# A decoder's attention stack: squares by halves, four rotation products, two sets of scaled rotary tables

**Profiler page.** How to read it: one execution, slowest core, us unless ns; L and a number is a source line. 1 busy time by engine, 2 the same in 40 slices (tenths; PEclk the granted TensorE clock), 3 DMA queues, 4 the chain that set the end, 5 groups by cost and what they waited for, 6 DMA issues and landing times. The chain is left out here.

```text
span 1332.3 us, 25833 instructions
## 1 busy us (share of the span) xinstructions
PE 1143.7 (86%) x9541; PEld 716.3 (54%) x9636; DVE 951.0 (71%) x1207; ACT 834.3 (63%) x1260; POOL 671.2 (50%) x522
## 2 busy tenths in 40 slices
PE   7787879998656898998988998899989989899975
PEld 2222347776224665656555655656555655566541
DVE  2798957776646787877877787867877786877733
ACT  4553446665354667776776767676767667676834
POOL 1555524443326665755655465755555555645510
PEclk9888969999878999999999999999999999999987
DMA  3000035100203443445334442444333532434310
GB/s 108 1 0 0 1 49 198 48 24 1 95 1 79 128 111 77 108 103 132 80 92 105 116 111 72 110 115 121 78 92 102 134 96 69 108 91 110 87 46 16
DMA packets 75507, 107.08 MB, mean 80 GB/s; under 512 B 25347, under 2 KB 31938, under 8 KB 75002
## 3 DMA queue, kind: packets, MB, share of 16 engines
q1 hardware_dynamic: 75386, 105.47, 30.3%
HBM read 30.89 MB, written 0.59 MB: 24 GB/s over the span
## 5 line engine op out<-in xcount | busy, mean ns | idle before, releaser
L1673 POOL TENSOR_TENSOR st_sq_sum<-h 128x512 f32<-128x512 f32 x96 | 130.1, 1355 | 201.4 <-ACT h L1426 201.4
L1677 POOL TENSOR_TENSOR mo_w<-mo_w,x 128x512 f32<-128x512 f32 x96 | 122.3, 1274 | 154.0 <-DVE mo_w L1546 154.0
L1426 ACT ACTIVATE h<-banks 128x1024 f32<-128x1024 f32 x96 | 98.3, 1024 | 144.1 <-PE banks L1270 143.8
L1610 DVE TENSOR_REDUCE st_mx<-banks 128x8 f32<-128x512 f32 x96 | 66.4, 692 | 165.6 <-PE banks L1307 165.2
L1278 PE MATMUL banks<-st_sq_sum,head_ones 128*128 128x512 f32 x192 | 106.6, 637 | 47.9 <-POOL st_sq_sum L1673 46.6
L1556 DVE SCALAR_TENSOR_TENSOR st_turned<-st_rn,mo_w 128x1024 f32<-128x1024 f32 x96 | 124.3, 1295 | 5.9 <-POOL mo_w L1678 5.5
L1545 DVE TENSOR_TENSOR x<-banks,st_scaled 128x1024 f32<-128x1024 f32 x96 | 117.0, 1218 | 15.4 <-ACT h L1426 14.0
L1290 PEld LDWEIGHTS banks<-st_wv,stream 128*128 128x128 f32 x768 | 100.7, 192 | 49.7 <-issue 49.3
L1678 POOL TENSOR_TENSOR mo_w<-mo_w,x 128x512 f32<-128x512 f32 x96 | 122.5, 1276 | 0.0
L1307 PE MATMUL banks<-st_k_blocks,st_qT 128*32 128x128 f32 x3072 | 105.5, 279 | 16.9 <-DMA st_k_blocks<-st_turned 16.9
L1331 PEld LDWEIGHTS banks<-st_p_blocks,st_vs 128*64 128x64 f32 x1536 | 77.8, 137 | 74.2 <-issue 72.9
(11 more groups left out here) (230 smaller groups left out, 2629.2 us busy)
## 6 DMA issues: line engine op xcount, KB each, us to landing
st_qT<-st_turned SPq DMA_DIRECT2D x192, 128.0 KB, 2.4
st_k_blocks<-st_turned SPq DMA_DIRECT2D x384, 64.0 KB, 2.0
st_vs<-st_vn SPq DMA_DIRECT2D x96, 192.0 KB, 2.5
st_w_raw<-in_w_qk SPq DMA_DIRECT2D x12, 512.0 KB, 4.7
st_vs<-st_vn SPq DMA_DIRECT2D x96, 48.0 KB, 2.1
mo_w_all<-gate_rows SPq DMA_DIRECT2D x1, 3072.0 KB, 12.9
st_wv<-in_w_v SPq DMA_DIRECT2D x12, 256.0 KB, 3.0
st_wo<-in_wo SPq DMA_DIRECT2D x12, 256.0 KB, 3.1
```

Of the source, the lines that this page charges most:

```text
L1673: nc.gpsimd.tensor_tensor(sq_sum[:], sq[:, 0, :], sq[:, 1, :], ALU.add).then_inc(sq_summed.sem, 1)
L1677: nc.gpsimd.tensor_tensor(cos_part[:, which, 0, :], cos_part[:, which, 0, :], sin_part[:, 1, :], ALU.subtract).then_inc(add_done.sem, 1)
```

**Timings so far.**

| | before |
|---|---|
| median of three runs | 1338.29 us |
| profiled execution | 1334.07 us |
| span in the profile | 1332.3 us |
| TensorE busy | 1143.7 us (86%) |
| VectorE busy | 951.0 us (71%) |
| ScalarE busy | 834.3 us (63%) |
| GpSimd busy | 671.2 us (50%) |
| TensorE busy, 300 to 1330 us | 891.0 us of 1030, mean granted clock 0.96 |

**Reference program.**

```python
q = l2norm(q) * qs;  k = l2norm(k) * ksc
q = q * cos * scale + rotate_half(q) * sin * scale      # rotate_half(x) = [-x2, x1]
k = k * cos / scale + rotate_half(k) * sin / scale
out = local_attention(q, k, v)                          # windows of 32, each sees 64 keys
x = out @ Wo + x
x = ffn_layer(shift_tokens(x), ...) + x                 # layer norm, gated GELU, hidden 341
```

**Patch.** The square becomes two instructions, each of which waits for its own bank only. The two rotation products of 1024 columns become four of 512, in an order in which GpSimd's subtraction can start after the first two and its addition after the other two; the projection of the next unit may overwrite a bank once both products from it are done. The tables get a second set, so that the next layer's are scaled in steps 4 to 7, one instruction a step, instead of steps 11 and 12. To make room, three temporary buffers of the FFN move into places that earlier stages no longer use.

```diff
-            last.then_inc(qk_done.sem, 1)
+                last.then_inc(qk_done.sem, 1)          # once for each part
...
-            if product_done.any(s.turn, 2 * h):
-                pe.wait_ge(*product_done.at(s.turn, 2 * h))
             for part in range(2):
+                if product_done.any(s.turn, 4 * h + part - 1):
+                    pe.wait_ge(*product_done.at(s.turn, 4 * h + part - 1))
...
         def square(s, h):
-            ac.wait_ge(*qk_done.at(s.turn, h + 1))
             if sq_summed.any(s.turn, h):
                 ac.wait_ge(*sq_summed.at(s.turn, h))
-            A(sq[:], QK_BANKS, ACT.Square).then_inc(sq_done.sem, 1)
+            for part in range(2):
+                ac.wait_ge(*qk_done.at(s.turn, 2 * h + part + 1))
+                A(sq[:, part, :], ps[:, part, :], ACT.Square).then_inc(sq_done.sem, 1)
...
         def rotate(s, h):
-            dv.wait_ge(*sq_done.at(s.turn, h + 1))
+            table = scaled[:, (s.turn + h // 16) % 2, which]
+            dv.wait_ge(*sq_done.at(s.turn, 2 * h + 1))
             dv.wait_ge(*scaled_done.at(s.turn, 4 * (h // 16) + 2 * which + 2))
+            v.tensor_tensor(cos_part[:, which, 0, :], ps[:, 0, :], table[:, 0, 0, :], ALU.mult).then_inc(product_done.sem, 1)
+            dv.wait_ge(*sq_done.at(s.turn, 2 * h + 2))
+            if add_done.any(s.turn, 2 * h - 1):
+                dv.wait_ge(*add_done.at(s.turn, 2 * h - 1))
+            v.tensor_tensor(sin_part[:, 1, :], ps[:, 1, :], table[:, 1, 1, :], ALU.mult).then_inc(product_done.sem, 1)
             if add_done.any(s.turn, 2 * h):
                 dv.wait_ge(*add_done.at(s.turn, 2 * h))
-            v.tensor_tensor(sin_part[:], QK_BANKS, scaled[:, which, 1], ALU.mult).then_inc(product_done.sem, 1)
-            v.tensor_tensor(cos_part[:, which], QK_BANKS, scaled[:, which, 0], ALU.mult).then_inc(product_done.sem, 1)
+            v.tensor_tensor(sin_part[:, 0, :], ps[:, 0, :], table[:, 1, 0, :], ALU.mult).then_inc(product_done.sem, 1)
+            v.tensor_tensor(cos_part[:, which, 1, :], ps[:, 1, :], table[:, 0, 1, :], ALU.mult).then_inc(product_done.sem, 1)
...
                if s.unit(h):                                          # GpSimd
-                    pool.wait_ge(*sq_done.at(s.turn, h + 1))
+                    pool.wait_ge(*sq_done.at(s.turn, 2 * h + 2))
...
-                    pool.wait_ge(*product_done.at(s.turn, 2 * h + 2))
+                    pool.wait_ge(*product_done.at(s.turn, 4 * h + 2))
                     nc.gpsimd.tensor_tensor(cos_part[:, which, 0, :], cos_part[:, which, 0, :], sin_part[:, 1, :], ALU.subtract).then_inc(add_done.sem, 1)
+                    pool.wait_ge(*product_done.at(s.turn, 4 * h + 4))
                     nc.gpsimd.tensor_tensor(cos_part[:, which, 1, :], cos_part[:, which, 1, :], sin_part[:, 0, :], ALU.add).then_inc(add_done.sem, 1)
...
+                if 4 <= t < 8 and not s.last:                           # ScalarE
+                    scale_table(s, (t - 4) // 2, t % 2, 1)
...
-                if t in (11, 12) and not s.last:
-                    ac.wait_ge(*product_done.at(s.turn, 2 * (t + 4)))
-                    scale_table(s, t - 11, 1)
```

More of the change, by code:

```diff
@@ L578, in _ @@
         pe.wait_ge(cross.line_in.sem, 32)
-        nc.tensor.matmul(ps[0:HEADS, 7, :], cross.rel[:], cross.onehot[:, 0:512], start=True, stop=True).then_inc(cross.line_done.sem, 1)
-        nc.tensor.matmul(ps[0:HEADS, 5, 0:SPAN - 512], cross.rel[:], cross.onehot[:, 512:SPAN], start=True, stop=True).then_inc(cross.line_done.sem, 1)
+        nc.tensor.matmul(ps[0:HEADS, 7, :], cross.rel[:], cross.onehot[0:BUCKETS, 0:512], start=True, stop=True).then_inc(cross.line_done.sem, 1)
+        nc.tensor.matmul(ps[0:HEADS, 5, 0:SPAN - 512], cross.rel[:], cross.onehot[0:BUCKETS, 512:SPAN], start=True, stop=True).then_inc(cross.line_done.sem, 1)
         def product(out, weight, e, j, high, low, start, stop):
@@ L657, in _ @@
         ac.wait_ge(cross.line_done.sem, 2)
-        A(cross.line[:, 0:512], ps[0:HEADS, 7, :], ACT.Copy).then_inc(cross.line_copied.sem, 1)
-        A(cross.line[:, 512:SPAN], ps[0:HEADS, 5, 0:SPAN - 512], ACT.Copy).then_inc(cross.line_copied.sem, 1)
+        A(cross.line[0:HEADS, 0:512], ps[0:HEADS, 7, :], ACT.Copy).then_inc(cross.line_copied.sem, 1)
+        A(cross.line[0:HEADS, 512:SPAN], ps[0:HEADS, 5, 0:SPAN - 512], ACT.Copy).then_inc(cross.line_copied.sem, 1)
         nc.scalar.preload_act_table_set("silu_and_others")
@@ L828, in __init__ @@
         self.place["bias"] = sb("bias", [P, 4, HEADS, KEYS])
-        self.rel, self.onehot, self.line = sb("rel", [BUCKETS, HEADS]), sb("onehot", [BUCKETS, SPAN]), sb("line", [HEADS, SPAN])
+        self.rel, self.onehot, self.line = sb("rel", [BUCKETS, HEADS]), sb("onehot", [P, SPAN]), sb("line", [P, SPAN])
         self.loaded, self.line_in, self.line_done, self.line_copied, self.line_out, self.bias_in = (flow(n) for n in (
@@ L834, in load @@
         sp.dma_start(self.rel[:], d["rel"]).then_inc(self.line_in.sem, 16)
-        sp.dma_start(self.onehot[:], d["onehot"]).then_inc(self.line_in.sem, 16)
+        sp.dma_start(self.onehot[0:BUCKETS], d["onehot"]).then_inc(self.line_in.sem, 16)
         for name, src, _ in self.LOADS:
@@ L842, in spread_bias @@
         sp.wait_ge(self.line_copied.sem, 2)
-        sp.dma_start(d["line"], self.line[:]).then_inc(self.line_out.sem, 16)
+        sp.dma_start(d["line"], self.line[0:HEADS]).then_inc(self.line_out.sem, 16)
         sp.wait_ge(self.line_out.sem, 16)
@@ L1101, in build_stack @@
     y_high, y_low = sb("y_high", [P, 2, SEQ], F32R), sb("y_low", [P, 2, SEQ], F32R)
-    scaled = sb("scaled", [P, 2, 2, 2, SEQ])
+    scaled = sb("scaled", [P, 2, 2, 2, 2, SEQ])
     w1 = sb("w1", [P, 2 * HID])
@@ L1111, in build_stack @@
     prob = sb("prob", [P, 2, 8, 64])
-    sin_part, sq, oT, blocks = spare
+    sin_part, sq, oT, blocks, rows4, gate = spare
     cos_part = blocks[:, 0:4, :].rearrange("p (w a) c -> p w a c", w=2)
@@ L1120, in build_stack @@
     rstd = sb("rstd", [P, SEQ])
-    xn = sb("xn", [P, SEQ])
-    gate = sb("gate", [P, 2, SEQ])
-    act = sb("act", [P, 3, SEQ])
+    act, xn = rows4[:, 0:3, :], rows4[:, 3, :]
     w_raw, wv, wo, rope_scale, table = places.w_raw, places.wv, places.wo, places.rope_scale, places.table
@@ L1137, in build_stack @@
     scaled_done = flow("scaled_done", 4)
-    qk_done, sq_done, sq_summed, norm_done, ln_done, r_done, rope_done = (flow(n, UNITS) for n in (
-        "qk_done", "sq_done", "sq_summed", "norm_done", "ln_done", "r_done", "rope_done"))
-    product_done, add_done = flow("product_done", 2 * UNITS), flow("add_done", 2 * UNITS)
+    qk_done, sq_done = flow("qk_done", 2 * UNITS), flow("sq_done", 2 * UNITS)
+    sq_summed, norm_done, ln_done, r_done, rope_done = (flow(n, UNITS) for n in (
+        "sq_summed", "norm_done", "ln_done", "r_done", "rope_done"))
+    product_done, add_done = flow("product_done", 4 * UNITS), flow("add_done", 2 * UNITS)
     v_done, v_copied = flow("v_done", UNITS), flow("v_copied", UNITS)
@@ L1437, in root, with scale_table @@
             A(rn[:, h % 2, :], rn[:, h % 2, :], ACT.Exp, bias=C["ln_scale"], scale=-0.5).then_inc(r_done.sem, 1)
-        def scale_table(s, which, ahead):
+        def scale_table(s, which, part, ahead):
             ac.wait_ge(*scale_in.at(s.turn, 16 * ahead + 16))
-            for part in range(2):
-                col = 2 * which + part
-                A(scaled[:, which, :, part, :], table[:, 2 * which:2 * which + 2, :], ACT.Copy, scale=rope_scale[:, col:col + 1]).then_inc(scaled_done.sem, 1)
+            if ahead and product_done.any(s.turn, 0):
+                ac.wait_ge(*product_done.at(s.turn, 0))
+            col = 2 * which + part
+            A(scaled[:, (s.turn + ahead) % 2, which, :, part, :], table[:, 2 * which:2 * which + 2, :], ACT.Copy, scale=rope_scale[:, col:col + 1]).then_inc(scaled_done.sem, 1)
         def copy_out(s, n):
@@ L1471, in gelu @@
                 ac.wait_ge(*act_done.at(s.turn, 3 * job + j // 2))
-            A(gate[0:ROWS[j], j % 2, :], (V_BANK if j == 1 else OUT_BANK[job % 2])[0:ROWS[j], :], ACT.Gelu, bias=ffn_param[0:ROWS[j], 5 + j:6 + j]).then_inc(gate_done.sem, 1)
+            A(gate[j % 2][0:ROWS[j], :], (V_BANK if j == 1 else OUT_BANK[job % 2])[0:ROWS[j], :], ACT.Gelu, bias=ffn_param[0:ROWS[j], 5 + j:6 + j]).then_inc(gate_done.sem, 1)
         def body(s):
@@ L1524, in _ @@
         for which in range(2):
-            scale_table(Steps(0, True, False), which, 0)
+            for part in range(2):
+                scale_table(Steps(0, True, False), which, part, 0)
         ac.wait_ge(pads_zero.sem, 3)
@@ L1596, in gated @@
                 dv.wait_ge(*w2_step.at(s.turn, 3 * job))
-            v.scalar_tensor_tensor(act[0:rows, j, :], (OUT_BANK[job % 2] if j == 0 else V_BANK)[0:rows, :], ffn_param[0:rows, 2 + j:3 + j], gate[0:rows, j % 2, :],
```

(4 more changed lines are left out.)

**Predicted.** The prediction took TensorE's stops for the sum of squares, 46.6 us in all, as the link to shorten. Its terms, -26 + 7 + 3 = -16 us, gave 1322 us, range 1305 to 1337 us.

**Outcome.** Faster: a run takes 2.6% less time than it did.

| | before | after |
|---|---|---|
| median | 1337.96 us (1336.59 to 1340.41, 4 runs) | 1303.01 us (1301.19 to 1304.47, 4 runs) |
| ratio to before, 95% interval | | 0.9736 [0.9716, 0.9757] |
| profiled execution, span | 1334.07, 1332.3 us | 1301.97, 1300.2 us |
| stack: VectorE's first to last score maximum | 871.3 us | 842.2 us |

What follows compares the result with a forecast made beforehand.

Steps and rivals of the forecast that it cites:

- The table scaling is merely moved to lighter units: about 1 us each way: Scaling of the next layer's rotary tables on ScalarE: shifted to lighter units, about 1 us each way.
- The adds on GpSimd start earlier: GpSimd's additions after the rotation products: they begin earlier, about 1 us.
- The sum starts about 0.4 us earlier, I take 26 us: TensorE's wait before the norm product: halved squares start the sum 0.4 us earlier, 80 waits, at most 33 us, 26 taken.
- I give back 7 us for that: Scores of odd units wait for key blocks; a faster TensorE runs into this more often, 7 us lost.
- VectorE pays 0.3 us a unit: Four rotation products instead of two: 0.3 us more a unit, hidden except 12 times after a residual, 3 us.
- The slower outcome, 1344 us: VectorE's 29 us delays key copies 0.3 us in half the units, square's gain lost; slower by over 0.2%: chance 0.14.

**Why the direction was right and the size wrong.**

The kernel became 35 us faster (ratio 0.9736), where 16 us were forecast. The share of each part is given in us of the stack of layers, measured from VectorE's first score maximum to its last in one profiled execution of each kernel: 871.3 us before, 842.2 us after. The main cause is in two parts. First, the scaling of the next layer's rotary tables used to stand on ScalarE ahead of the copy of the residual stream on which the next layer's first projection waits; that is gone, and the kernel with nothing but this part of the change took 11.4 us less of stack. Second, halved squares and four products bring the work of GpSimd forward from both ends: its additions start after two products, and its sum of squares finds the squares sooner; together 17.7 us of the stack. Another 3 us of the 32 between the two profiled executions lie ahead of and behind the stack; the medians are 35 us apart. So the direction was right in part for a reason that the forecast put at nothing.

**"The table scaling is merely moved to lighter units: about 1 us each way" — this step failed.** The tables were judged by ScalarE's load and not by what stood behind them in its order. Two table instructions took 2.17 us right ahead of the copy, and VectorE waited 17.4 us for its ten copies, 2.78 us for each of the five at a change of layer; after the change it waited 7.0 us, 0.70 us for each. With the tables back in steps 11 and 12 of the 16 steps of a layer, ahead of the copy, the step after them took 14.15 us again, against 12.06; with them in the same steps but behind the copy it took 12.07 us and the whole kernel 1303.65 us. So it is the order, not the load. Five layers at 2.0 us make 10 us of the 11.

**"The adds on GpSimd start earlier", put at about 1 us as well — this step failed too.** GpSimd's busy share of 50% hid that in single steps its work reached past the point at which the next unit's squares were ready. With its first addition made to wait for all four products, and nothing else changed, the kernel took 1319.86 us instead of 1303.01, and the stack was 14.1 us longer: the sum of squares of one unit started 3.82 us into its step instead of 2.23, behind the last probabilities and low weights, which themselves took longer there (1.71 instead of 0.74 us).

**"The sum starts about 0.4 us earlier, I take 26 us" — the mechanism is there, the size was wrong.** It was sized from a TensorE idle time of 46.6 us, about half of which was 95 matmuls of 0.38 us that are missing from the trace: an estimated 20 to 25 us were idle, less than the 26 us that were to be saved there. The weight loads' wait for the sum, which has no such gap, fell by only 13 us, from 62.4 to 49.3. Undoing only the halved square cost 8.2 us of stack in a trace of its shortest run, and 15 us by the medians. And the halved square with two products of 1024 columns gave nothing at all (861.2 us of stack against 859.9 without it), since the earlier squares then met a GpSimd that was still busy: TensorE's wait for the sum fell from 65.4 to 53.0 us, but its transposes waited 17.1 us for the probabilities instead of 10.9.

**"I give back 7 us for that", for key blocks that the DMAs bring too late** — about half: TensorE's idle time ahead of the scores went from 16.9 to 20.1 us.

**VectorE pays 0.3 us a unit, 29 us of work in all, of which 3 us reach the time** — the work was put too high. An instruction of 512 columns reads 0.68 us, but the next one starts 0.60 us after it. In the timeline of the changed kernel the four products and the start of the instruction behind them:

```profile
678.93 0.68 DVE L1545 TENSOR_TENSOR mo_w<-banks,st_scaled 128x512 f32<-128x512 f32 x1
679.53 0.68 DVE L1549 TENSOR_TENSOR x<-banks,st_scaled 128x512 f32<-128x512 f32 x1
680.12 0.68 DVE L1552 TENSOR_TENSOR x<-banks,st_scaled 128x512 f32<-128x512 f32 x1
680.72 0.68 DVE L1553 TENSOR_TENSOR mo_w<-banks,st_scaled 128x512 f32<-128x512 f32 x1
681.32 0.67 DVE L1647 TENSOR_REDUCE st_rs<-st_prob 128x8 f32<-128x512 f32 x1
```

They take 2.39 us from start to start. In the kernel before, the two products and the reduction:

```profile
706.11 1.22 DVE L1545 TENSOR_TENSOR x<-banks,st_scaled 128x1024 f32<-128x1024 f32 x1
707.25 1.22 DVE L1546 TENSOR_TENSOR mo_w<-banks,st_scaled 128x1024 f32<-128x1024 f32 x1
708.38 0.68 DVE L1640 TENSOR_REDUCE st_rs<-st_prob 128x8 f32<-128x512 f32 x1
```

From the first start to the third that is 2.27 us. So the split costs 0.12 us a unit, an estimated 11.5 us of VectorE's time in 96 units. VectorE's whole busy time rose by 15.2 us, from 951.0 to 966.2, but it is no measure of the split: with four products and the whole square it was 949.5 us. The slower outcome, 1344 us, took VectorE's 29 us as its ground, and it doesn't follow from its own terms either: 48 units at 0.3 us make 14 us, and with the square's gain lost about 1352 us.

One effect the forecast left out is TensorE's clock. Before the change, the 2.32 us of idle time ahead of the next layer's projection were followed, in four of five layers, by a stretch in which the granted clock fell to the lower of its two levels, 1.2 GHz; in the changed kernel it fell behind none of these projections. The step behind, in one layer before and after (start and end, length, busy time and count of TensorE, its weight loads, VectorE, ScalarE and GpSimd, granted clock, share of the DMA engines, GB/s):

```profile
678.53:686.60 8.07, 8.02 (x86) 5.98 (x87) 5.87 (x9) 5.30 (x9) 3.72 (x3) 0.81 0.25 59
667.32:674.97 7.65, 6.98 (x87) 4.77 (x87) 6.99 (x11) 5.27 (x9) 4.29 (x4) 1.00 0.23 54
```

With the tables back ahead of the copy the stack was 11.1 us longer, where the step behind the tables explains 10.4. The trace of that kernel shows longer steps where the clock fell: step 13 took 8.30 and 8.28 us in the two middle layers in which it fell there, and 7.64 and 7.63 us in the other two; and steps 7 and 8 took 9.52 and 8.41 us in the one layer where it fell in them, against 7.59 to 8.38 and 7.02 us. That the idle time makes the clock fall wasn't tried by itself, and why step 15 was 0.7 us shorter there stays open.

**What to carry to other kernels.**

Judge an instruction that is moved by what stands behind it in its engine's fixed order, at the point where it stood and at the point where it goes: 2.17 us of work on an engine that is busy 63% cost 2 us each time because the layer's critical copy was queued behind it. In a software pipeline an engine at half load can still be the one that a single step waits for; look at whether its next instruction starts with a wait or without one, as the sum of squares did here. And when two parts of a change each shorten one side of the same meeting point, test them both alone and together: here one gave nothing alone and the other 5 to 10 us, and both together 18 to 20 us.

**What the runs showed of the hardware.**

A VectorE instruction whose inputs both lie in SBUF and a GpSimd instruction that reads SBUF hold each other up. GpSimd's sum of squares takes 1.26 us at the shortest, and 1.28 us was its median before. With the change its median went to 1.45 us and its mean from 1.36 to 1.49 us, and the timeline shows where it now meets VectorE: it starts while VectorE's normalisation still runs, whose inputs both lie in SBUF: in one step after the change,

```profile
701.14 1.23 DVE L1563 SCALAR_TENSOR_TENSOR st_turned<-st_rn,mo_w 128x1024 f32<-128x1024 f32 x1
...
701.47 2.04 POOL L1680 TENSOR_TENSOR st_sq_sum<-h 128x512 f32<-128x512 f32 x1 [2.78 <-ACT h L1426]
```

the record of 2.04 us ends at 703.51, 1.14 us after the normalisation's end at 702.37, so nearly all of its 1.26 us lies behind it. The other way round it was VectorE that waited: a product of two SBUF tiles, which took 683 ns in the mean before, took 1.76 us beside a sum that had started first (and had itself met the end of a normalisation, at 711.50 us):

```profile
711.18 1.45 POOL L1680 TENSOR_TENSOR st_sq_sum<-h 128x512 f32<-128x512 f32 x1 [3.31 <-ACT h L1426]
711.41 1.76 DVE L1594 TENSOR_TENSOR cr_bias<-st_dx,st_rstd 128x512 f32<-128x512 f32 x1
```

The rotation products, which read one input from PSUM, kept their 0.68 us. The Trainium skill, "SBUF — State Buffer", section "Who interferes with whom", says that a VectorE instruction with two SBUF inputs contends with a GpSimd instruction that reads SBUF; its section "SBUF: two separate sides" says that whoever starts first blocks the other for its whole length. By that rule the trace agrees within about 0.15 us, with 2.04 and 1.76 us in these two places. The contention takes back a part of what the earlier squares give: 13 us of GpSimd's busy time, 143.2 us instead of 130.1. How much of that reaches the end wasn't tried.
